# Moving two norms to ScalarE and two sums to VectorE in the second stage of a Mamba and channel-mix layer

**Profile.** How to read it: one execution, slowest core, us unless ns; L and a number is a source line. 1 busy time by engine, 2 the same in 40 slices (tenths; PEclk the granted TensorE clock), 3 DMA queues, 4 the chain that set the end, 5 groups by cost and what they waited for, 6 DMA issues and landing times. The chain is left out here.

```text
span 1626.3 us, 19835 instructions
## 1 busy us (share of the span) xinstructions
PE 1208.0 (74%) x5376; PEld 984.1 (61%) x5376; DVE 1393.7 (86%) x2262; ACT 915.5 (56%) x2326; POOL 784.5 (48%) x413
## 2 busy tenths in 40 slices
PE   2462959595959595969595959696967668888886
PEld 1351848484848474847474747484755556777775
DVE  3589999999989998899889989999989751999995
ACT  2856565656656665656565647574746212566563
POOL 0044545454545454545545454555555650455553
PEclk8775979797969796979697979797979779999997
DMA  2233131314141414040404141413231252444410
GB/s 79 52 82 66 59 91 48 92 47 99 40 100 39 111 26 112 27 111 26 112 27 111 30 108 31 107 36 102 39 95 40 71 178 68 147 156 150 139 62 26
DMA packets 80244, 127.69 MB, mean 79 GB/s; under 512 B 22160, under 2 KB 44304, under 8 KB 80144
## 3 DMA queue, kind: packets, MB, share of 16 engines
q1 hardware_dynamic: 80144, 126.67, 28.6%
HBM read 71.04 MB, written 29.62 MB: 62 GB/s over the span
## 5 line engine op out<-in xcount | busy, mean ns | idle before, releaser
L312 POOL TENSOR_TENSOR sb_decay<-sb_decay,sb_c_ring 128x1024 f32<-128x1024 f32 x256 | 599.1, 2356 | 584.5 <-DVE sb_inj L841 581.8
L854 DVE TENSOR_TENSOR_SCAN sb_decay<-sb_decay,dbx 128x1024 f32<-128x1024 f32 x256 | 571.5, 2273 | 13.7
L588 PE MATMUL p_y<-sb_decay,sb_ident 128*128 128x256 f32 x2048 | 495.9, 401 | 25.2 <-ACT sb_yo L421 13.6
L588 PEld LDWEIGHTS p_y<-sb_decay,sb_ident 128*128 128x128 f32 x2048 | 407.0, 202 | 93.8 <-ACT sb_yo L421 18.4
L439 ACT ACTIVATE sb_decay<-sb_dt,sb_a_neg 128x256 f32<-128x256 f32 x1024 | 426.7, 495 | 0.0
L524 PE MATMUL dbx<-sb_bd,sb_stack 48*128 48x256 f32 x1024 | 193.9, 324 | 245.8 <-DVE sb_decay L854 234.5
L524 PEld LDWEIGHTS dbx<-sb_bd,sb_stack 48*128 48x128 f32 x1024 | 150.0, 208 | 296.0 <-DVE sb_decay L854 263.3
L448 ACT ACTIVATE sb_sq<-sb_decay 128x64 f32<-128x64 f32 x256 | 78.8, 308 | 392.7 <-DVE sb_decay L854 391.1
L765 DVE TENSOR_SCALAR sb_decay<-sb_decay 128x1280 f32<-128x1280 f32 (+1 forms) x192 | 175.5, 914 | 27.5 <-ACT sb_decay L439 19.9
L537 PE MATMUL p_a<-sb_xconv,sb_w_dt 128*128 128x256 f32 x256 | 93.5, 528 | 72.8 <-DVE sb_xconv L710 72.8
L537 PEld LDWEIGHTS p_a<-sb_xconv,sb_w_dt 128*128 128x128 f32 x256 | 64.4, 264 | 91.1 <-DVE sb_xconv L710 39.0
(11 more groups left out here) (118 smaller groups left out, 1641.1 us busy)
## 6 DMA issues: line engine op xcount, KB each, us to landing
sb_c_ring<-c_d SPq DMA_DIRECT2D x128, 256.0 KB, 4.0
sb_stack<-sb_stage_hi SPq DMA_DIRECT2D x128, 66.0 KB, 2.5
sb_stack<-sb_stage_lo SPq DMA_DIRECT2D x128, 66.0 KB, 2.4
xc_d<-sb_xconv SPq DMA_DIRECT2D x16, 512.0 KB, 2.6
sb_stack<-sb_stage_hi SPq DMA_DIRECT2D x128, 64.0 KB, 2.3
y_d<-sb_yo SPq DMA_DIRECT2D x16, 512.0 KB, 3.0
sb_decay<-xc_d SPq DMA_DIRECT2D x16, 512.0 KB, 3.7
sb_decay<-y_d SPq DMA_DIRECT2D x16, 512.0 KB, 4.7
```

Of the source, the lines that this page charges most:

```text
L312: pl.tensor_tensor(h, h, cc, ALU.mult).then_inc(s_p, 1)
L588: ins = te.matmul(p_y[:, 0:B * T], ident[:, :], decay[1 - par][:, :, :, m * CH:(m + 1) * CH], start=(n == 0), stop=(n == N - 1))
L854: v.tensor_tensor_scan(hh, hh, dbx[:, b, :], 0.0, ALU.mult, ALU.add).then_inc(s_scan, 1)
```

**Timings so far.**

| what | value |
|---|---|
| time, median of 3 runs | 1631.15 us (1626.58 to 1632.37) |
| the profiled execution | 1628.12 us, its span 1626.3 us |
| busy, whole span | PE 74%, DVE 86%, ACT 56%, POOL 48% |
| busy in 1445 to 1460 us (second stage), of 15.00 us | PE 13.46, DVE 14.79, ACT 9.35, POOL 8.32 us |
| granted TensorE clock there | 1.00 |
| from one tile's first xk product to the next tile's | 14.28 us (1430.53 to 1444.81) |

**Task.**

```python
x = x + attn(layernorm(x))        # attn: in_proj, conv, selective scan, gate, out_proj, norm
x = x + ffn(layernorm(x))

# the end of attn, with the norm applied to residual + out:
y   = y * silu(z)
out = y @ out_proj_w.T + out_proj_b
r   = residual + out
attn = alpha * (r - mean(r)) / (sqrt(var(r, ddof=1)) + 1e-6) + beta

# ffn
xr = mu_r * x + (1 - mu_r) * x_prev
xk = mu_k * x + (1 - mu_k) * x_prev
ffn = sigmoid(xr @ W_r.T) * (square(relu(xk @ W_k.T)) @ W_v.T)
```

**Change tried.** Both norms become one ScalarE activation per sequence with scale 1/std and bias -mean/std; VectorE works out the bias. VectorE forms x2 in two operations and makes the last sum. GpSimd adds beta to the loaded x and out_b to the loaded xn1, each after a wait for VectorE's progress. ScalarE's sigmoid for r moves from the next pass to the end of the same pass, and VectorE's `gate_v` moves ahead of `mix`.

```diff
 # GpSimd
-            def make_x2(u):
-                n = nrm[u % 2][:, :, :]
-                pool.wait_ge(s_nrm, 2 * (u + 1))
-                pl.tensor_tensor(n, n, ab, ALU.mult).then_inc(s_x2, 1)
...
-                pl.tensor_tensor(n, n, bb, ALU.add).then_inc(s_x2, 1)
...
-                pl.tensor_tensor(xr0[u % 4], xr0[u % 4], n, ALU.add).then_inc(s_x2, 1)
-            def make_out(u):
...
-                pl.tensor_tensor(r, r, xr0[u % 4], ALU.add).then_inc(s_out, 1)
+            def add_beta(u):
                 pool.wait_ge(s_ld_x[u % 4], 16 * (u // 4 + 1))
+                pl.tensor_tensor(xr0[u % 4], xr0[u % 4], bb, ALU.add).then_inc(s_xb, 1)
             for j in range(-3, NT + 1):
                 if has(j + 2):
+                    need(pool, s_mv2, 2 * (j + 1))
                     add_out_b(j + 2)
-                if has(j + 1):
-                    make_x2(j + 1)
-                if has(j - 1):
-                    make_out(j - 1)
+                if has(j + 2):
+                    need(pool, s_mix, 4 * (j + 1))
+                    add_beta(j + 2)
 # ScalarE
+            def norm2(u):
+                act.wait_ge(s_r2, 2 * (u + 1))
+                need(act, s_f_ps, u - 1)
+                for b in range(B):
+                    sc.activation(xf[u % 2][:, b, :], xr0[u % 4][:, b, :], ACT.Identity, bias=std[u % 2][:, 6, b:b + 1],
+                                  scale=std[u % 2][:, 4, b:b + 1]).then_inc(s_xf, 1)
+            def norm1(u):
+                act.wait_ge(s_r1, 2 * (u + 1))
...
+                    sc.activation(nrm[u % 2][:, b, :], xn1[u % 3][:, b, :], ACT.Identity, bias=std[u % 2][:, 5, b:b + 1],
+                                  scale=std[u % 2][:, 2, b:b + 1]).then_inc(s_nrm, 1)
                     sqrt2(j)
                 if has(j + 1):
                     sqrt1(j + 1)
-                if has(j - 1):
-                    sigmoid_r(j - 1)
+                if has(j):
+                    norm2(j)
+                if has(j + 1):
+                    norm1(j + 1)
                 if has(j):
                     move_xf(j)
...
                 if has(j):
                     square_k(j)
+                    sigmoid_r(j)
 # VectorE
                 v.reciprocal(d[:, 4, :], d[:, 3, :]).then_inc(s_r2, 1)
-                for b in range(B):
-                    v.tensor_scalar(xf[u % 2][:, b, :], xr0[u % 4][:, b, :], mv[u % 2][:, 1, b, 0:1], d[:, 4, b:b + 1],
-                                    ALU.subtract, ALU.mult).then_inc(s_xf, 1)
+                dve.wait_ge(s_r2, 2 * u + 1)
+                v.scalar_tensor_tensor(out=d[:, 6, :], in0=mv[u % 2][:, 1, :, 0], scalar=-1.0, in1=d[:, 4, :],
+                                       op0=ALU.mult, op1=ALU.mult).then_inc(s_r2, 1)
...
+            def make_x2(u):
+                dve.wait_ge(s_nrm, 2 * (u + 1))
+                v.tensor_tensor(n, n, ab, ALU.mult).then_inc(s_x2, 1)
...
+                v.tensor_tensor(xr0[u % 4], xr0[u % 4], n, ALU.add).then_inc(s_x2, 1)
+            def add_x2(u):
+                dve.wait_ge(s_rv, u + 1)
+                v.tensor_tensor(r, r, xr0[u % 4], ALU.add).then_inc(s_out, 1)
...
                     norm1(j + 1)
+                if has(j - 1):
+                    gate_v(j - 1)
+                    add_x2(j - 1)
                 if has(j):
                     mix(j)
                 if has(j + 3):
                     make_gate(j + 3)
-                if has(j - 1):
-                    gate_v(j - 1)
+                if has(j + 1):
+                    make_x2(j + 1)
                 if has(j + 3):
                     add_xc(j + 3)
```

More of the change, by code:

```diff
@@ L983, in gate_ffn_phase @@
         mv = ring("mv", [P, 2, B, 2])
-        std = ring("std", [P, 5, B])
+        std = ring("std", [P, 7, B])
         p_z = ps("z", [P, EG * W])
@@ L990, in gate_ffn_phase @@
             sem(n) for n in ("eps", "zero", "z_ps", "sig", "gate", "xcd", "yd", "ygT"))
-        s_o_ps, s_ob, s_res, s_st1, s_mv1, s_sd1, s_e1, s_r1, s_nrm, s_x2 = (
-            sem(n) for n in ("o_ps", "ob", "res", "st1", "mv1", "sd1", "e1", "r1", "nrm", "x2"))
+        s_o_ps, s_ob, s_xb, s_res, s_st1, s_mv1, s_sd1, s_e1, s_r1, s_nrm, s_x2 = (
+            sem(n) for n in ("o_ps", "ob", "xb", "res", "st1", "mv1", "sd1", "e1", "r1", "nrm", "x2"))
         s_st2, s_mv2, s_sd2, s_r2, s_xf, s_f_ps, s_xfT, s_halo, s_diff, s_mix = (
@@ L1030, in _ @@
             pool.wait_ge(s_w, 16 * 12)
-            ab = alpha.rearrange("p (o d) -> p o d", o=1).broadcast_to([P, B, D])
             bb = beta.rearrange("p (o d) -> p o d", o=1).broadcast_to([P, B, D])
@@ L1038, in add_out_b @@
                 pl.tensor_tensor(xn1[u % 3], xn1[u % 3], ob, ALU.add).then_inc(s_ob, 1)
-            def make_x2(u):
-                n = nrm[u % 2][:, :, :]
-                pool.wait_ge(s_nrm, 2 * (u + 1))
-                pl.tensor_tensor(n, n, ab, ALU.mult).then_inc(s_x2, 1)
-                pool.wait_ge(s_x2, 3 * u + 1)
-                pl.tensor_tensor(n, n, bb, ALU.add).then_inc(s_x2, 1)
-                pool.wait_ge(s_x2, 3 * u + 2)
-                pool.wait_ge(s_ld_x[u % 4], 16 * (u // 4 + 1))
-                pl.tensor_tensor(xr0[u % 4], xr0[u % 4], n, ALU.add).then_inc(s_x2, 1)
-            def make_out(u):
-                r = res[u % 2][:, :, :]
-                pool.wait_ge(s_rv, u + 1)
-                pl.tensor_tensor(r, r, xr0[u % 4], ALU.add).then_inc(s_out, 1)
+            def add_beta(u):
+                pool.wait_ge(s_ld_x[u % 4], 16 * (u // 4 + 1))
+                pl.tensor_tensor(xr0[u % 4], xr0[u % 4], bb, ALU.add).then_inc(s_xb, 1)
             for j in range(-3, NT + 1):
                 if has(j + 2):
+                    need(pool, s_mv2, 2 * (j + 1))
                     add_out_b(j + 2)
-                if has(j + 1):
-                    make_x2(j + 1)
-                if has(j - 1):
-                    make_out(j - 1)
+                if has(j + 2):
+                    need(pool, s_mix, 4 * (j + 1))
+                    add_beta(j + 2)
         @block.scalar
@@ L1073, in sqrt2 @@
                 sc.activation(std[u % 2][:, 3, :], mv[u % 2][:, 1, :, 1], ACT.Sqrt, bias=eps[:, :]).then_inc(s_sd2, 1)
+            def norm2(u):
[6 more added lines that the diff above has]
+                act.wait_ge(s_r1, 2 * (u + 1))
+                need(act, s_x2, 2 * (u - 1))
+                for b in range(B):
+                    sc.activation(nrm[u % 2][:, b, :], xn1[u % 3][:, b, :], ACT.Identity, bias=std[u % 2][:, 5, b:b + 1],
+                                  scale=std[u % 2][:, 2, b:b + 1]).then_inc(s_nrm, 1)
             def sqrt1(u):
@@ L1218, in norm2 @@
                 v.reciprocal(d[:, 4, :], d[:, 3, :]).then_inc(s_r2, 1)
-                dve.wait_ge(s_r2, u + 1)
-                need(dve, s_f_ps, u - 1)
-                for b in range(B):
-                    v.tensor_scalar(xf[u % 2][:, b, :], xr0[u % 4][:, b, :], mv[u % 2][:, 1, b, 0:1], d[:, 4, b:b + 1],
-                                    ALU.subtract, ALU.mult).then_inc(s_xf, 1)
+                dve.wait_ge(s_r2, 2 * u + 1)
+                v.scalar_tensor_tensor(out=d[:, 6, :], in0=mv[u % 2][:, 1, :, 0], scalar=-1.0, in1=d[:, 4, :],
+                                       op0=ALU.mult, op1=ALU.mult).then_inc(s_r2, 1)
             def apply_gate(u):
@@ L1236, in norm1 @@
                 v.reciprocal(d[:, 2, :], d[:, 1, :]).then_inc(s_r1, 1)
[L1237 to L1241, removed]
+                dve.wait_ge(s_r1, 2 * u + 1)
+                v.scalar_tensor_tensor(out=d[:, 5, :], in0=mv[u % 2][:, 0, :, 0], scalar=-1.0, in1=d[:, 2, :],
+                                       op0=ALU.mult, op1=ALU.mult).then_inc(s_r1, 1)
+            def make_x2(u):
+                n = nrm[u % 2][:, :, :]
+                ab = alpha.rearrange("p (o d) -> p o d", o=1).broadcast_to([P, B, D])
+                dve.wait_ge(s_nrm, 2 * (u + 1))
+                v.tensor_tensor(n, n, ab, ALU.mult).then_inc(s_x2, 1)
+                dve.wait_ge(s_x2, 2 * u + 1)
+                dve.wait_ge(s_xb, u + 1)
+                v.tensor_tensor(xr0[u % 4], xr0[u % 4], n, ALU.add).then_inc(s_x2, 1)
+            def add_x2(u):
+                r = res[u % 2][:, :, :]
+                dve.wait_ge(s_rv, u + 1)
+                v.tensor_tensor(r, r, xr0[u % 4], ALU.add).then_inc(s_out, 1)
             def mix(u):
@@ L1277, in stats2 @@
             def stats2(u):
-                dve.wait_ge(s_x2, 3 * (u + 1))
+                dve.wait_ge(s_x2, 2 * (u + 1))
                 for b in range(B):
```

**Effect.** The kernel now needs 1.4% more time.

| kernel | median | ratio to the kernel before, 95% interval |
|---|---|---|
| before | 1630.88 us (1626.58 to 1632.37, 4 runs) | |
| changed | 1654.51 us (1651.07 to 1656.59, 4 runs) | 1.0144 (1.0121 to 1.0168) |

The changed kernel is slower by 23.6 us. Its profiled execution took 1653.56 us, with a span of 1651.8 us, 25.5 us longer than before. Between the first and the last tile's transposes of the second stage lie 212.76 us before (1397.14 to 1609.90) and 236.04 us after (1400.84 to 1636.88). These 23.28 us are nearly all of the loss. The rest is a fill whose first transposes start 3.70 us later and a drain that is 1.48 us shorter.

The account below looks back on a forecast made before the run. The prediction took a loop through TensorE and ScalarE, not VectorE, to bound the second stage at 14.6 us per tile. From 1631 us it added 5 over 15 tiles and took off 3 for fill and drain: 1633 us, range 1620 to 1646.

Parts of the forecast that it names:

- VectorE no longer sets the pace: Second stage: VectorE loses two norms and the GpSimd collision, gains three sums; about 12.3 us of work per tile.
- The loop through TensorE and ScalarE sets the period: Second stage: 11.01 us from transpose to end of r plus a 3.62 us gap; TensorE's period 14.6 us, 0.35 more.
- the gap from the end of r to the next transposes: Second stage, between tiles: sigmoid, table load, square root, two norms, small operations and hand-overs; 3.62 us, against 3.27 before.
- Two norms on ScalarE at 0.85 us: In the gap before the transposes: two norms on ScalarE take 0.85 us, half of the four scalings' 1.70.
- The other terms: Rest of the gap: sigmoid 0.60, load 1.28, square root 0.29, about 0.6 us for two small VectorE operations and hand-overs.
- a second danger: TensorE in the second stage: a longer pause costs it the full clock; unpriced; slower by over 0.5% given 0.26.
- Fill and drain 3 us shorter: Filling and draining get shorter as x2 and the last sum leave GpSimd; 3 us off.

**Why the prediction was wrong.**

The prediction was 1633 us with a range of 1620 to 1646; 1654.5 us was measured. The main cause of the loss is TensorE's clock. The change lengthens TensorE's pause between the product v of one tile and the transposes of the next from 1.54 to 2.09 us. After 8 of 12 such pauses the granted clock fell to 0.50, and the 16 products for z (p_z) that follow took about 5.30 instead of 3.62 us. That is 13.3 us in the trace (42.2 us in those 8 groups, against 8 x 3.62). With the pause filled by extra products, and the rest left as it was, the clock stayed at 1.00 and the kernel took 1638.4 us, 16.1 us less.

The other parts are smaller. From the first to the last tile's transposes the changed kernel needs 23.3 us more. Beside the 13.3 us, 6.6 us are the longer pauses themselves, 0.55 us in each of 12 tiles. Another 2.1 us lie in the second tile, where the pause grew from 0.47 to 2.09 us and p_z took 5.51 instead of 5.02, and 1.1 us in the last tile but one.

Point by point:

- **VectorE no longer sets the pace: right.** The two products of xk fell from 2.79 to 0.88 us, and VectorE was busy for 10.87 of the 15 us from 1445 to 1460, against 14.79 before. Its work per tile was estimated at 12.3 us, and the trace has 36.92 us in three tiles (1434.52 to 1482.39), 12.3 us each. This relief gained nothing, since another loop was as long.
- **The loop through TensorE and ScalarE sets the period: right.** The prediction took 11.01 us from the transposes to the end of the product r, and the trace shows 11.01 (1434.52 to 1445.53) wherever the clock held. For the gap from the end of r to the next transposes it took 3.62 us, and 3.81 were measured (1462.06 to 1465.87). This gap now holds the sigmoid of r, the table load, the square root, the norm and the small operations between them.
- **Two norms on ScalarE at 0.85 us: too short.** They took 1.09. The price was half of four ScalarE scalings of the same size that read only a scale as a pointer, while the norm reads a scale and a bias. The other terms held: the sigmoid 0.60, the load 1.28, the square root 0.29, and 0.55 where 0.6 was put for the small operations and hand-overs. So the tile was 14.83 us at full clock, not 14.6. The Trainium skill (ScalarE: Activation LUTs, "What ACT_TABLE_LOAD costs") says that an activation with a bias pointer takes about 280 ns and 0.833 ns per element, that a further pointer operand adds about 93 ns, and that two in a row overlap by about 93 ns. From this page's figures the pair over 256 elements comes to 1.08 us, an estimate, and the trace agrees with 1.09.
- **The clock as "a second danger", with no price: this is the step that failed.** The prediction named a longer pause of TensorE that costs it the full clock, but its sum took every product at full clock, as the granted clock of 1.00 before the change had it. Yet it forecast itself that the gap ahead of the transposes grows by 0.35 us. One long p_z costs 1.68 us, and pricing this danger for all the tiles (some 13 x 1.7 = 22 us) would have put 1655 us among the cases. That this meets the measured time would have been luck, as only 8 p_z were long, for 13.3 us, and other terms made up the rest. The upper bound of 1646 excluded it. With the clock held by the filled pause the time was 1638.4 us, which is inside the range. The Trainium skill (TensorE: Matmul & The Clock Gate, "What's actually happening") says that the throttled state is the default and that activity releases it; the trace agrees: 0.50 after 8 of the 12 pauses, 1.00 under steady work.
- **Fill and drain 3 us shorter, as GpSimd loses x2 and the last sum: wrong in sign.** The first transposes came 3.70 us later (1400.84 against 1397.14), 1.33 us of it already there when the first product of `out_proj` began. In the fill the ScalarE norm stands ahead of the sigmoids for z, and their table load began at 1390.59 instead of 1386.78. The drain was 1.48 us shorter. Together they cost 2.2 us, beside the 2.1 us of the second tile.

The order on ScalarE and the engine of the second norm decide how long the pause is. With the sigmoid of r put into the next pass, and the last sum behind the gate, but both norms still on ScalarE, the table load for the square root no longer waits for r. The pause was 1.41 us and the kernel took 1626.5 us, 0.9974 of the time before. With the second norm alone back on VectorE the pause was 1.54 us and the time 1635.7 us. Either step alone kept the clock at full rate in the steady tiles, from the second one on.

**What to carry to other kernels.**

Before work is taken off the busiest engine, look for the loop that is nearly as long: here it ran through TensorE, a table load, a square root and a norm back to the transposes, and the change put a sigmoid that waits for r and a slower norm into it. Where TensorE stands close to full use, as here (busy for 13.46 of 15 us before the change), a change that lengthens its pause by half a microsecond should be priced twice, once for the pause and once for the case that the products behind it run at half clock. An in-order engine that switches tables should be ready with the load before its late input arrives; here moving one sigmoid into the next pass, and a last sum behind the gate, was worth 28 us against the changed kernel.

**What the runs showed of the hardware.**

With otherwise steady work in this stage, pauses of 1.41 and 1.54 us in tile after tile left the granted clock at 1.00, and so did a single one of 1.78 us in the kernel with the sigmoid moved. Pauses of 2.09 us, equal to 0.01 us from tile to tile, cost it in 8 of 12 tiles and not in the other 4; the order of the p_z groups was long, long, short, over and over. What decides between equal pauses was not tried.

The length of a single pause doesn't settle it either. Where the kernel before begins to drain, the clock fell after a pause of 1.54 us, the transposes and a further pause of 0.47 us:

```profile
1583.59 0.66 PE L1154 MATMUL p_f<-sb_ident,sb_xf 128*128 128x128 f32 x4 [1.54 <-DVE sb_xf L1222]
1584.72 5.41 PE L1145 MATMUL p_o<-sb_decay,sb_ygT 128*128 128x256 f32 x16 [0.47 <-DVE sb_ygT L1229]
```

The granted clock was 1.00 up to 1584.70 and 0.50 from 1586 to 1588, and the 16 products of `out_proj` took 5.41 us, where 3.62 is their time at full clock. So the price of a lost clock could be read from the trace before the change.

Here TensorE was kept at full clock by products that nobody reads: 1.89 us of them in each tile, after which the transposes still waited 0.36 us for the norm, made the changed kernel 16.1 us faster.
